# One pre-norm layer on eight cores: attention and feed forward laid out anew around 128-token tiles, with projections placed between attention steps

## The chip, the cores and the metric

The kernel runs on the eight cores of one Trainium2 chip (cores 0 to 3 on one die, 4 to 7 on the other). Every core runs the same program on other data. The metric is the device time of the slowest core in microseconds (us), lower is better. The engines of a core are called PE (TensorE, matrix products), PEld (its weight loads), DVE (VectorE), ACT (ScalarE), POOL (GpSimd) and SP (SyncE, which issues DMAs). Each takes its own instructions in the order in which the program lists them.

## The reference

Four sequences of 4096 tokens, width 2048, go through attention and a feed forward, each with a layer norm ahead of it and its input added behind it. There are 16 query heads and 4 key/value heads of width 128, a rotation of q and k by position, an RMS norm of each head, and a causal softmax.

```python
def _L0_attn_ref(x, wq, wk, wv, wo):          # x: 4 x 4096 x 2048
    q = (x @ wq).reshape(b, t, 16, 128)
    k = (x @ wk).reshape(b, t, 4, 128)
    v = (x @ wv).reshape(b, t, 4, 128)
    q = _rms_norm(_apply_rope(q, cos, sin))
    k = _rms_norm(_apply_rope(k, cos, sin))
    k, v = jnp.repeat(k, 4, axis=2), jnp.repeat(v, 4, axis=2)
    scores = jnp.einsum('bqhd,bkhd->bhqk', q, k) * scale
    probs = jax.nn.softmax(jnp.where(causal, scores, MASK_VAL), axis=-1)
    y = jnp.einsum('bhqk,bkhd->bqhd', probs, v).reshape(b, t, 2048)
    return y @ wo

def _L0_ffn_ref(x, w_gate, w_up, w_down):     # hidden width 8192
    return (silu(x @ w_gate.T) * (x @ w_up.T)) @ w_down.T

x = x + _L0_attn_ref(_layernorm(x), wq, wk, wv, wo)
x = x + _L0_ffn_ref(_layernorm(x), w_gate, w_up, w_down)
```

## The kernel before

Two cores share a sequence. Each owns 2048 of its tokens as queries, in four slots of 512, and keeps K and V of all 4096 tokens in SBUF (kT, V). All activations lie feature-major: 128 features on the partitions, 512 tokens along a row, so that a product of 128 features by 128 outputs by 512 tokens is one matmul. The host hands in x transposed. Each phase is written as one function that lists the instructions of all engines (ctx.op); phases follow each other with barriers. The phases, with their lines:

- ph_kv (L354): K and V of 4096 tokens, and a second time of the 2048 own ones (xkvT has 6144 columns, so that diagonal tiles stand at fixed places). Per group of 512 tokens TensorE also sums x and x squared over the features with a column of ones (L412, L428; ScalarE squares, L422), multiplies a row of means by column sums of the weights as a correction (L479, L500), and sums squares of k (L550). V is scaled and evicted by ScalarE (L508) out of one PSUM tile, ps_V. Beside it wq and wo are cast to bf16 and laid out anew in HBM (L595).
- ph_slots (L686), for each slot: q for 16 heads (q_P, L760), its rotation on DVE (q_R), a square on ScalarE, a sum by TensorE (L791) and a row of norms (q_S), broadcast over partitions by an f32 matmul (q_F through bcastF, L298). Then attention by pairs of heads: for each tile of 128 keys two score matmuls (L853), an exponential on ScalarE over both heads (L880), two matmuls that sum the probabilities into one partition (L894), two that multiply by V (L901). Two tiles are in flight, with no other work of TensorE between them. Row sums are inverted on one partition and broadcast by f32 matmuls (L932, L935). Then the output projection (L982, weights wqb from HBM in two buffers), the residual, and the second layer norm by TensorE sums (L1016, L1020); its result goes to HBM.
- ph_f1 (L1090): ln2T of all 2048 tokens is loaded, then for each of 64 blocks of 128 hidden units 64 matmuls for gate (L1128), 64 for up (L1141), silu on ScalarE (L1150), the product on DVE (L1153), which goes to HBM (scr_gated). Weights wgb and wub come by casting DMAs from POOL in runs of 128 columns; w_down is cast by way of wds into scr_wd.
- ph_f2 (L1190): units of 512 tokens by 1024 output features accumulate over the 64 blocks (L1252) from gld and wdl, which are read back from HBM; DVE adds the residual (L1264).

POOL issues the casting DMAs (f32 in HBM, bf16 in SBUF), SP nearly all others.

## Time and profile before

| | us |
|---|---|
| median of 3 runs (6432.72 to 6470.67) | 6445.3 |
| the profiled execution, slowest core (its span, first to last instruction) | 6516.6 |
| the same execution, spans of the other cores | 6411.6 to 6510.7 |
| PE busy / ACT busy / DVE busy in it | 5296.9 / 1358.0 / 996.7 |

The trace belongs to one execution and shows core 4, its slowest core. Its time is read as the span of the slowest core. "Busy" counts the time in which an engine works on an instruction; matmuls overlap, so the mean duration of one is longer than the distance at which they start. The granted clock is a share of TensorE's full 2.4 GHz; the lower of its two usual levels, 1.2 GHz, is 0.50. "Idle before, releaser" says for how long an engine stood still before a group of instructions and whose end let it go on. Some matmul records are missing, so a count in the trace can lie a few per cent under the program's.

### The profile page before, as it was taken

What the parts mean: (1) busy time and instruction counts of PE and PEld (TensorE: products, weight loads), DVE (VectorE), ACT (ScalarE), POOL (GpSimd) and SP (SyncE); (2) the same over time, 40 slices, a digit from 0 to 9 for tenths busy, and PEclk for the clock granted to TensorE, in tenths of its full rate; (3) what the DMA queues carried; (4) which work ended last, traced back from release to release, by engine and by line L of the source; (5) the groups of instructions that cost most, each with busy time, mean ns of one, the idle gap of its engine ahead of it and who ended that gap; (6) DMA issues with size and microseconds to landing.
All of it is one profiled execution on the core that took longest, in us unless ns stands there. A gap on an engine that the chain in (4) does not pass through costs nothing. (4 is left out here: it accounts for less than half of the span.)

```text
span 6516.6 us, 56637 instructions; the slowest of 8 cores (6411.6 to 6516.6 us)
## 1 busy us (share of the span) xinstructions
PE 5296.9 (81%) x20949; PEld 2035.5 (31%) x21360; DVE 996.7 (15%) x1236; ACT 1358.0 (21%) x1451; POOL 310.0 (5%) x382
## 2 busy tenths in 40 slices
PE   5777767747874788657886299999999998999999
PEld 1222222212221222212222044444444443444444
DVE  1222224114112400033000100000000000000000
ACT  1222213312541266214663000000000000000000
POOL 0000000000000000000000001111110110000000
PEclk8777778777887789768988699999999999999888
DMA  7445412023002200220001466666777775878665
GB/s 108 69 70 88 74 34 52 15 86 83 1 25 89 69 1 1 79 62 29 1 1 54 118 92 95 95 94 94 95 96 97 97 97 96 265 262 270 232 221 174
DMA packets 581435, 599.36 MB, mean 92 GB/s; under 512 B 343601, under 2 KB 454194, under 8 KB 581170
## 3 DMA queue, kind: packets, MB, share of 16 engines
q0 software_dynamic: 346016, 272.65, 27.4%
q1 hardware_dynamic: 235154, 323.06, 15.5%
q8 instruction: 180, 2.95, 0.2%
q14 instruction: 85, 0.70, 0.0%
HBM read 625.02 MB, written 125.83 MB: 115 GB/s over the span
## 5 line engine op out<-in xcount | busy, mean ns | idle before, releaser
L1252 PE MATMUL pDa<-gld,wdl 128*128 128x512 bf16 x4014 | 955.7, 402 | 38.5 <-DMA wdl<-scr_wd 33.1
L1128 PE MATMUL pG<-ln2T,wgb 128*128 128x512 bf16 x4015 | 891.1, 379 | 82.2 <-DMA wub<-wuT 78.0
L1141 PE MATMUL pU<-ln2T,wub 128*128 128x512 bf16 x4013 | 889.6, 379 | 4.4
L880 ACT ACTIVATE probs<-pS,kbb,rsc 128x1024 bf16<-128x1024 f32 (+3 forms) x640 | 729.8, 1140 | 503.5 <-PE pS L853 317.7
L1252 PEld LDWEIGHTS pDa<-gld,wdl 128*128 128x128 bf16 x4096 | 418.5, 102 | 575.7 <-issue 278.6
L1128 PEld LDWEIGHTS pG<-ln2T,wgb 128*128 128x128 bf16 x4096 | 400.8, 98 | 563.6 <-issue 81.2
L1141 PEld LDWEIGHTS pU<-ln2T,wub 128*128 128x128 bf16 x4096 | 401.0, 98 | 483.1
L982 PE MATMUL pY<-lyT,wqb 128*128 128x512 bf16 x1001 | 280.3, 445 | 254.8 <-DMA wqb<-scr_wo 238.6
L1150 ACT ACTIVATE silo<-pG 128x2048 f32<-128x2048 f32 x64 | 120.1, 1877 | 1621.0 <-PE pG L1128 1621.0
L894 PE MATMUL pR<-probs,selb 128*1 128x512 bf16 (+3 forms) x1280 | 381.6, 381 | 92.7 <-ACT probs L880 49.9
L1153 DVE TENSOR_TENSOR gst<-silo,pU 128x2048 bf16<-128x2048 f32 x64 | 146.4, 2288 | 1679.0 <-PE pU L1141 1679.0
L853 PE MATMUL pS<-qT,kT 128*128 128x512 bf16 (+3 forms) x1244 | 384.9, 409 | 15.2 <-issue 7.1
L901 PE MATMUL pY<-probs,V 128*128 128x512 bf16 (+3 forms) x1242 | 376.0, 383 | 6.8 <-issue 6.7
L760 PE MATMUL pS<-xbq,wqb 128*128 128x512 bf16 x992 | 305.3, 473 | 62.4 <-DMA wqb<-scr_wq 21.0
L495 PE MATMUL ps_V<-wvb,xb 128*128 128x512 bf16 x756 | 223.6, 462 | 161.7 <-ACT V L508 161.7
L982 PEld LDWEIGHTS pY<-lyT,wqb 128*128 128x128 bf16 x1024 | 111.6, 111 | 427.8 <-issue 347.6
L474 PE MATMUL ps_K<-xb,wkb 128*128 128x512 bf16 x744 | 201.3, 429 | 4.6 <-ACT rtc L457 4.0
L853 PEld LDWEIGHTS pS<-qT,kT 128*128 128x128 bf16 x1280 | 118.4, 105 | 271.5 <-issue 210.1
L863 DVE TENSOR_TENSOR pS<-pS,trib 128x256 f32<-128x256 f32 x128 | 55.4, 433 | 927.1 <-PE pS L853 920.4
L760 PEld LDWEIGHTS pS<-xbq,wqb 128*128 128x128 bf16 x1024 | 114.9, 117 | 262.1 <-issue 201.4
L1264 DVE TENSOR_TENSOR ost<-pDa,o1t 128x512 f32<-128x512 f32 x64 | 44.3, 692 | 948.4 <-PE pDa L1252 894.2
L894 PEld LDWEIGHTS pR<-probs,selb 128*1 128x1 bf16 x1280 | 58.7, 80 | 374.3 <-issue 371.0
(115 smaller groups left out, 2594.2 us busy)
## 6 DMA issues: line engine op xcount, KB each, us to landing
gld<-scr_gated SPq DMA_DIRECT2D x64, 1024.0 KB, 7.1
wdl<-scr_wd SPq DMA_DIRECT2D x64, 1024.0 KB, 12.3
wdl<-scr_wd POOLq DMA_DIRECT2D x64, 1024.0 KB, 10.6
wgb<-wgT POOLq DMA_DIRECT2D x64, 512.0 KB, 16.2
wub<-wuT POOLq DMA_DIRECT2D x64, 512.0 KB, 22.1
wds<-wdT POOLq DMA_DIRECT2D x64, 512.0 KB, 23.5
scr_wd<-wds SPq DMA_DIRECT2D x64, 512.0 KB, 17.8
scr_gated<-gst SPq DMA_DIRECT2D x64, 512.0 KB, 16.6
```

Source lines behind the costliest of these rows:

```text
L474: ctx.op("tensor", lambda e, kc=kc, pi=pi, dk=dk, xb=xb: e.matmul(ps_K[:, pi * 512:(pi + 1) * 512], wkb[:, dk * KD + kc * 128: dk * KD + ( ...
L495: ctx.op("tensor", lambda e, ts=ts, dk=dk, xb=xb: e.matmul(ps_V[:, 0:KD], xb[:, dk * 512 + ts * 128: dk * 512 + ts * 128 + 128], wvb[:, dk ...
L760: ctx.op("tensor", lambda e, qc=qc, dk=dk, qp=qp, buf=buf: e.matmul(qp, wqb[buf][:, dk * 128:(dk + 1) * 128], xbq[:, dk * 512:(dk + 1) * 512],
L853: noff=noff, g2=g2: e.matmul(pS[g2][:, h * 512 + noff: (h + 1) * 512], kT[:, kv * KEXT + pos * 128: kv * KEXT + (pos + 1) * 128], qT[:, (h ...
L880: rcol=rcol: e.activation(A(probs[g2], noff, [[1024, 128], [512, 2], [1, 512 - noff]]), A(pS[g2], noff, [[1024, 128], [512, 2], [1, 512 - ...
L894: it=it: e.matmul(pR[0:1, h * 512 + noff:h * 512 + 512], onescol, probs[g2][:, h * 512 + noff:(h + 1) * 512], start=(it == 0), stop=(it == ...
L901: pos=pos, it=it: e.matmul(pY[:, h * 512 + noff:(h + 1) * 512], V[:, pos * KD + kv * 128: pos * KD + (kv + 1) * 128], probs[g2][:, h * 512 ...
L982: ctx.op("tensor", lambda e, dk=dk, yf=yf, pO=pO, buf=buf: e.matmul(pO, wqb[buf][:, yf * 128:(yf + 1) * 128], yT[:, yf * 512:(yf + 1) * 51 ...
L1128: ctx.op("tensor", lambda e, dk=dk, gi=gi, buf=buf: e.matmul(pG[:, gi * 512:(gi + 1) * 512], wgb[buf][:, dk * 128:(dk + 1) * 128], ln2T[:, ...
L1141: ctx.op("tensor", lambda e, dk=dk, gi=gi, buf=buf: e.matmul(pU[:, gi * 512:(gi + 1) * 512], wub[buf][:, dk * 128:(dk + 1) * 128], ln2T[:, ...
L1153: ctx.op("vector", lambda e, buf=buf: e.tensor_mul(gst[buf][:, :], silo[:, :], pU[:, :]), waits=[("tm", m_u), ("sm", mk["silu_s"]), (f"d_g ...
L1252: pD=pD: e.matmul(pD[:, dki * 512:(dki + 1) * 512], wdl[buf][:, hci * DSW + dki * 128: hci * DSW + dki * 128 + 128], gld[buf][:, hci * 512 ...
```

## The change

The program is written anew; it computes the same layer. What each core owns becomes 128-token tiles: of every 256 tokens one core has one tile and the other the next, and both hold K and V of all 4096 tokens, each token once. The order of the tiles is a table of the host (core_order).

- **Layout.** Norms, projections and the output are token-major: 128 tokens on the partitions. Layer norms take DVE's bn_stats and one ScalarE pass (ln_norm); the normed tile is turned to feature-major by 16 transposes on TensorE through an identity (ln_tr). A projection unit is 16 matmuls: a 128 by 128 block of normed tokens stands, 512 columns of the weights move (unit). q and k are rotated by two DVE products out of PSUM and an add on POOL, normed by a multiply on POOL, and then transposed in pairs (qk_unit, qk_pair_tr).
- **Attention.** One head at a time; a step takes two tiles of 128 keys for 512 queries (scores, one exponential over both, values two steps later). The sums of probabilities of two steps are four matmuls with 32 columns of ones, each into its own 32 partitions of one bank (sums); at a head's end two matmuls add the strips (totals). All heads of slot j read the chunks 0 to j.
- **Filler.** Projections are generators that yield after every four matmuls. attention() lets them go on before each step by a share of the step's cost in a table of constants (MM, TP), so that K, V and q of the next chunk, the output projection and the second norm of earlier slots are spread over the steps. Only chunk 0's K, V and the first four heads' q stand ahead of all attention.
- **Feed forward.** Two passes of 1024 tokens. gated (64 x 1024 a partition, bf16) and ln2T stay in SBUF. Each pass reads gate, up and down weights from HBM, 192 pieces of 128 x 2048, cast by DMAs from POOL into a ring of six buffers (f_issue). Gate and up take 512 tokens in four runs of 128 (ffn_up); down has gated standing, 512 output columns moving, and accumulates 8 tiles of tokens in the 8 banks (ffn_down). The output projection of slot 3 stands behind the first block of gate and up, the second norm of slots 2 and 3 between later blocks.
- One stream per engine without barriers between phases; HBM keeps x1, y and the second pass's normed tokens.

The core of the diff (old loops shortened to their matmuls):

```diff
-                    for dk in range(DK):
-                        for gi in range(NGRP):
-                            ctx.op("tensor", lambda e, dk=dk, gi=gi, buf=buf: e.matmul(
-                                pG[:, gi * 512:(gi + 1) * 512],
-                                wgb[buf][:, dk * 128:(dk + 1) * 128],
-                                ln2T[:, dk * OWN + gi * 512: dk * OWN + (gi + 1) * 512],
...
+class Filler:
+    def pump(self, ns):
+        self.credit += ns
+        while self.jobs and self.credit > 0:
+            ready, gen, _ = self.jobs[0]
+            if not ready():
+                self.credit = 0.0
+                return
+            try:
+                self.credit -= next(gen)
+            except StopIteration:
+                self.jobs.pop(0)
...
+        def unit(lhs, lhs_tok, b, step=4):
+            for dk in range(16):
+                tok = P.pe(lambda e, dk=dk: e.matmul(
+                    bk(b), lhs(dk), blk[:, dk * 512:(dk + 1) * 512], start=(dk == 0), stop=(dk == 15)),
+                    waits=[toks[dk // w]] + (list(lhs_tok) + b.free if dk == 0 else []), inc=(dk == 15))
+                if dk % step == step - 1:
+                    yield step * MM
...
+        def kv_job(c, evac):
+            for i in range(8):
+                yield from ln_tr(xnt[c, i], xnT[i], evac)
+                for cost in v_unit(c, i):
+                    yield cost
+                    pieces += 1
+                    if pieces == 1 and i + 1 < 8:
+                        xnt[c, i + 1] = ln_norm(xbufs[(i + 1) % 3], xld[c, i + 1])
+            w_done(xnT[7].vtok)
+            for i in range(0, 8, 2):
+                yield from k_pair(c, i)
...
+        def steps_of(j):
+            for h in range(NH):
+                st = [(8 * c + i, 8 * c + i + 1, 0) for c in range(j) for i in (0, 2, 4, 6)]
+                st += [(8 * j + r, 8 * j + 4 + r, 128 * r) for r in range(4)]
...
+            for k, (q, s, i, st, start) in enumerate(jobs):
+                tok = P.pe(lambda e, q=q, s=s, i=i, st=st, start=start, off=off: e.matmul(
+                    bk(bankM, off, 512 - off, 32 * q, 32), st, A(s["pr"].t, 512 * i + off, [[1024, 128], [1, 512 - off]]),
...
+        def attention(j, jobs, on_head):
+            rate = sum(c for _, _, c in jobs) / total
+            for s in steps:
+                fill.pump(rate * cost_of(s))
+                scores(s)
+                live.append(s)
+                if len(live) > 2:
+                    after(live.pop(0))
+            fill.drain()
...
+        attention(0, [(always, q_job(0, 1), QC), (always, kv_pre(1), 2), (always, q_job(0, 2), QC),
+                      (always, q_job(0, 3), QC)] + chunk_jobs(1), lambda h: None)
+        attention(1, [(always, kv_pre(2), 2), (always, q_job(1, 3), QC), (always, o_job(0), 4 * OC)]
+                  + chunk_jobs(2), lambda h: None)
+        attention(2, [(always, kv_pre(3), 2), (always, q_job(2, 3), QC)] + chunk_jobs(3), lambda h: None)
+        attention(3, [(always, q_job(3, 3), QC), (always, o_ln2_job(1, 0), 4 * OC + 4 * L2C),
+                      (always, o_ln2_job(2, 1), 4 * OC + 4 * L2C)], ring_head)
...
+        def ffn_up(b, hc, l2w, extra):
+            for which, bb in ((0, bg), (1, bu)):
+                blk, ld = f_piece()
+                for dk in range(16):
+                    for half in range(2):
+                        tok = P.pe(lambda e, dk=dk, half=half, blk=blk, bb=bb: e.matmul(
+                            bk(bb[half]), blk.t[:, dk * 128:(dk + 1) * 128],
+                            A(ln2T, half * 4 * D + dk * 128, [[8 * D, 128], [D, 4], [1, 128]]),
...
+        def ffn_down(b):
+            for n in range(4):
+                for hg in range(16):
+                    for t in range(8):
+                        for i in range(4):
+                            hc = 4 * hg + i
+                            tok = P.pe(lambda e, i=i, hc=hc, t=t, blk=blk: e.matmul(
+                                bk(banks[t]), A(gated, hc * 1024 + t * 128, [[NHC * 1024, 128], [1, 128]]),
+                                blk.t[:, i * 512:(i + 1) * 512], start=(hc == 0), stop=(hc == 63)),
```

Three places of the order. First TensorE in the middle of a slot's attention before: L853 are scores into pS, L894 sums into pR, L901 values into pY, each row four or two matmuls, with nothing else between.

```order
L853 MATMUL pS<-qT,kT 128x512 x4
L894 MATMUL pR<-probs,selb 1x512 x2
L901 MATMUL pY<-probs,V 128x512 x2
L894 MATMUL pR<-probs,selb 1x512 x2
L901 MATMUL pY<-probs,V 128x512 x2
L853 MATMUL pS<-qT,kT 128x512 x4
```

Now, in the last slot's attention (L660 scores, L681 values, L701 sums of four, L385 a projection's four matmuls, here the output projection from yO):

```order
L385 MATMUL psB<-W_51,yO 128x512 x4
L660 MATMUL psS<-qT,kT 128x512 x2
L681 MATMUL psB<-probs_53,V 128x512 x2
L385 MATMUL psB<-W_51,yO 128x512 x4
L660 MATMUL psS<-qT,kT 128x512 x2
L681 MATMUL psB<-probs_54,V 128x512 x2
L701 MATMUL psB<-probs_53,cbs 32x512 x2
L701 MATMUL psB<-probs_54,cbs 32x512 x2
L660 MATMUL psS<-qT,kT 128x512 x2
```

Values now stand two steps behind their scores, the sums of two steps stand together, and a projection's matmuls stand in between.

Second, TensorE at the start. Before, a group of 512 tokens begins with sums over features (L412, L428), a row turned to a column (L451), and then K (L474) and its correction (L479):

```order
L412 MATMUL ps_a<-xb,selb 1x512 x16
L428 MATMUL ps_b<-xsq,selb 1x512 x16
L451 MATMUL ps_rt<-cst,row_r 128x1 x4
L474 MATMUL ps_K<-xb,wkb 128x512 x16
L479 MATMUL ps_K<-negm,kcolsb 128x512
```

Now a tile of 128 normed tokens is transposed (L351) and multiplied by wv (L385), tile by tile, then K with the transposes of k in pairs (L465):

```order
L351 MATMUL psS<-cbs,xn 128x128 x16
L385 MATMUL psB<-W_51,ln2T 128x512 x16
L351 MATMUL psS<-cbs,xn 128x128 x16
L385 MATMUL psB<-W_51,ln2T 128x512 x16
L385 MATMUL psB<-W_52,ln2T 128x512 x48
L465 MATMUL psS<-cbs,qk_68 128x128 x4
L465 MATMUL psS<-cbs,qk_69 128x128 x4
```

The sums and corrections are gone, transposes stand in their place, and each waits for ScalarE's normed tile.

Third, POOL's queue in the feed forward. Before, three casting DMAs per block of hidden units, the third for w_down's way through HBM:

```order
L1101 DMA wgb<-wgT 128x16x128
L1106 DMA wub<-wuT 128x16x128
L1112 DMA wds<-wdT 128x2048
L1101 DMA wgb<-wgT 128x16x128
L1106 DMA wub<-wuT 128x16x128
```

Now the ring of six, one piece after the other (wf_70 to wf_75), here for w_down:

```order
L817 DMA wf_70<-wd 128x2048
L817 DMA wf_71<-wd 128x2048
L817 DMA wf_72<-wd 128x2048
L817 DMA wf_73<-wd 128x2048
L817 DMA wf_74<-wd 128x2048
```

Each DMA waits on POOL for TensorE's last matmul of the piece that lay in its buffer, six pieces ahead; POOL has nothing else to do there.

## Rows read from the trace of the kernel before

**Rows 1.** The page's slices: 40 equal parts of the span, tenths.

```profile
PE   5777767747874788657886299999999998999999
PEclk8777778777887789768988699999999999999888
```

**Rows 2.** Windows by stage, core 4: length; PE, PEld, DVE, ACT, POOL busy; clock, DMA, GB/s.

```profile
0.00:917.00 917.00, 625.01 (x2300) 233.72 (x2336) 208.29 (x192) 202.03 (x305) 33.71 (x51) 0.80 0.45 73
917.00:3671.00 2754.00, 1955.09 (x6607) 581.34 (x6736) 576.48 (x885) 1034.55 (x1081) 38.48 (x68) 0.80 0.15 43
3671.00:3749.00 78.00, 0.32 (x1) 0.06 (x2) 21.30 (x31) 0.00 (x0) 5.71 (x6) 0.50 0.65 157
3749.00:5519.00 1770.00, 1760.80 (x8028) 801.80 (x8192) 144.12 (x63) 121.41 (x65) 177.00 (x186) 1.00 0.69 94
5519.00:5567.00 48.00, 15.23 (x62) 6.54 (x64) 2.29 (x1) 0.00 (x0) 4.80 (x6) 0.73 0.85 273
...
6000.00:6516.00 516.00, 509.81 (x1997) 216.24 (x2035) 24.21 (x35) 0.00 (x0) 25.15 (x33) 0.85 0.64 214
```

**Rows 3.** Groups by line: operation, count | busy us, mean ns | idle before, releaser.

```profile
L982 PE MATMUL pY<-lyT,wqb 128*128 128x512 bf16 x1001 | 280.3, 445 | 254.8 <-DMA wqb<-scr_wo 238.6 <-DVE lyT L943 14.6 <-issue 0.9
L495 PE MATMUL ps_V<-wvb,xb 128*128 128x512 bf16 x756 | 223.6, 462 | 161.7 <-ACT V L508 161.7
...
L1264 DVE TENSOR_TENSOR ost<-pDa,o1t 128x512 f32<-128x512 f32 x64 | 44.3, 692 | 948.4 <-PE pDa L1252 894.2 <-DMA outT<-ost 52.6
```

**Rows 4.** Timeline in slot 3's attention: start, us, engine, operation [idle before, releaser].

```profile
3099.82 1.20 ACT L880 ACTIVATE probs<-pS,kbb,rsc 128x1024 bf16<-128x1024 f32 x1 [0.40 <-PE pY L901]
...
3100.56 1.20 PE L853 MATMUL pS<-qT,kT 128*128 128x512 bf16 x4
...
3101.36 1.20 ACT L880 ACTIVATE probs<-pS,kbb,rsc 128x1024 bf16<-128x1024 f32 x1 [0.34 <-PE pS L853]
...
3101.68 0.59 PE L894 MATMUL pR<-probs,selb 128*1 128x512 bf16 x2
...
3102.21 0.60 PE L901 MATMUL pY<-probs,V 128*128 128x512 bf16 x2
...
3102.74 0.59 PE L894 MATMUL pR<-probs,selb 128*1 128x512 bf16 x2
...
3103.71 1.20 PE L853 MATMUL pS<-qT,kT 128*128 128x512 bf16 x4
```

**Rows 5.** Timeline of TensorE in slot 0's q projection.

```profile
971.26 0.38 PE L791 MATMUL pS<-xsq,selb 128*1 128x512 bf16 x1 [1.73 <-ACT xsq L788]
971.57 1.12 PE L298 MATMUL pY<-rowr,onesrf_s 1*128 1x512 f32 x2
972.62 1.05 PE L740 MATMUL pR<-wqb,selb 128*1 128x128 bf16 x16
973.61 5.29 PE L760 MATMUL pS<-xbq,wqb 128*128 128x512 bf16 x16
```

**Rows 6.** Windows of the feed forward: first core 0 in gate and up, then core 5 in down.

```profile
4500.00:5500.00 1000.00, 1000.00 (x4635) 453.38 (x4634) 82.33 (x36) 69.45 (x37) 99.92 (x105) 1.00 0.66 94
...
6250.00:6400.00 150.00, 150.00 (x584) 62.62 (x582) 5.54 (x8) 0.00 (x0) 6.74 (x9) 0.83 0.66 228
```

**Rows 7.** Spans and mean granted clock by core.

```profile
core 0: 6433.8 us, clock 0.878
...
core 4: 6516.6 us, clock 0.866
```

**Rows 8.** Window of the first weight loads, core 4, while the casting queue is full.

```profile
20.00:40.00 20.00, 0.71 (x2) 0.29 (x3) 0.00 (x0) 0.00 (x0) 0.00 (x0) 1.00 1.15 165
```

**Rows 9.** DMA issues: queue, count, KB each, median us from issue to landing.

```profile
wds<-wdT POOLq DMA_DIRECT2D x64, 512.0 KB, 23.5
...
outT<-ost SPq DMA_DIRECT2D x64, 256.0 KB, 3.8
```

**Rows 10.** Groups by line: the silu, the only ScalarE pass of 2048 columns.

```profile
L1150 ACT ACTIVATE silo<-pG 128x2048 f32<-128x2048 f32 x64 | 120.1, 1877 | 1621.0 <-PE pG L1128 1621.0
```

More of the change, by code:

```diff
@@ L141, in op @@
             if fn is not None:
[L142 removed]
+                instr = fn(eng)
                 if inc is not None:
                     instr.then_inc(self.sems[inc], n)
[L145 to L154 removed]
```

1875 lines of the change are left out of this document (721 added, 1154 removed).

## The prediction

> **What bounds the kernel now.** I read the busy slices first, then the windows by stage, then the lines, then the timeline inside a stage. The slices [rows 1] show two halves: up to slice 22 TensorE is busy six or seven tenths at a granted clock of 0.7 to 0.8, after it nine tenths and more at 0.9 to 1.0. The windows [rows 2] give the stages: K/V projection to 917 us, the four slots (q projection, attention, output projection, second norm) to 3671, the load of ln2T to 3749, gate and up to 5519, a seam to 5567, down to the end. Gate and up run at the chip's dense rate: core 0 begins 4635 matmuls of 512 columns in 1000 us [rows 6], 215.7 ns each, at clock 1.00 (2.4 GHz). So the feed forward can give back almost nothing, and everything before 3749 us is where time lies. Counted from the code, that part holds about 8020 matmuls' worth of 512 columns (1632 for K and V over 6144 tokens with their rank-1 corrections, 576 for sums over features, 1088 for q, 1024 for the output, 3552 in attention, 150 small) or 1730 us at the dense rate, and 128 broadcasts in f32 at 1.12 us for the two records of one [rows 5], 145 us. That is 1875 us of work in 3749: a density of 0.50. Where the other half goes is in the rows: the q projection stops twice per head for a square, a row of norms and a broadcast [rows 5]; V waits 161.7 us for its own eviction, since it has one bank; the output projection waits 238.6 us for weights [rows 3]; in attention TensorE and ScalarE hand over to each other, 3.15 us for two steps of 12 matmuls (2.59 us dense), ScalarE idle 0.34 and 0.40 us before its exponentials [rows 4].
>
> **What goes.** The 2048 duplicated tokens (512 matmuls), all sums over features by TensorE (576), rank-1 corrections, f32 broadcasts, a part of the masked key columns, the two seams (78 and 48 us, rows 2), the round trip of gated and w_down through HBM. No stall that goes counts by itself: what is left is a new stream, so I sum that stream.
>
> **What TensorE then has to do**, at 215.7 ns per 512 columns. Feed forward: still 64 x 2 x 16 x 4 + 4096 = 12288, 2650 us. Projections: V and K of 4096 tokens 1024, q 1024, output 1024, together 3072, 663 us. Scores and values: per head 4j+4 steps, of which four are diagonal with widths 512, 384, 256, 128; over 16 heads and four slots 384 full and 256 diagonal steps, 544 full ones' worth, by 4, 2176 matmuls, 469 us. Totals over the four strips: 128, 28 us. The feed forward's moving operand is now read in four runs of 128 columns; every moving row before is one run of 512. I cost this at nothing, since the columns are the same, and leave the rest to the range.
>
> Two kinds have no row of their own. **Transposes**, 768 of normed tokens and 384 of q and k, 128 columns each. The nearest row is 16 matmuls of 128 moving columns in 0.99 us from start to start [rows 5], 62 ns each: 71 us. From above, a quarter-width matmul that overlaps nothing costs no more than the 0.38 us of a single 512 wide one [rows 5], 438 us; none can cost less than nothing. I take 71, as that row has the same moving width. The Trainium skill says (TensorE: Matmul & The Clock Gate, Part 4: PE-mode transpose) that a transpose inside a kernel took about 275 ns. No run here shows one; by the page the term would be 317 us, 246 more.
>
> **Sums of probabilities**: 1312 matmuls with 32 output columns, 1120 full ones' worth. A narrow stationary alone buys nothing: in attention the one-column sums take 0.53 us for two, as the 128-column values do, and those 0.53 against 0.43 also show that a change between narrow and wide costs about 0.1 us [rows 4]. If the four strips of a pair run one after another they cost 242 us, if all at once 60. No row is near either, so I take the middle, 151. The 320 changes in and out add 320 x 2 x 0.1 = 64 us, which no other work hides. TensorE's stream is then 2650 + 663 + 469 + 28 + 71 + 151 + 64 = 4096 us.
>
> **What lies on the path beside it.** (1) Start: the first token tile and the norm come before the first transpose; a 2 MB weight lands in about 12.5 us at the 165 GB/s that the queue reaches when it is full [rows 8], and the norm needs four statistics at about 0.69 us like any 512 columns on DVE [rows 3] and a 2048-wide pass of 1.88 us on ScalarE [rows 10]: 20 us. (2) The first eight tiles have no attention to fill with. Each norm can start only behind the eviction of the tile ahead and ends ahead of the next transposes: 1.0 + 2.8 + 0.3 + 0.5 + 1.9 + transposes 1.0 + six handovers at an estimated 0.2 = 8.7 us against 16 x 0.2157 + 1.0 = 4.4 of TensorE: 8 x 4.3 = 35 us. (3) Each pair of k or q tiles is transposed one unit (3.45 us) behind its last matmul, and square, two rotations, POOL's add and multiply take about 5.5 us (POOL taken at 1.2 us a pass, between DVE's 0.69 and twice that; no row has one). In the opening that is 6 pairs x 2 us = 12; in the first attention a unit is stretched by a quarter, 16 pairs x 1.2 = 20. (4) The same norm chain in the first two attentions: 5.5 us and 6.9 us per tile there, 8 x 3 + 8 x 1.2 = 34. (5) Ends of heads and bursts: the next head's values wait for one eviction of bank A on DVE, and a 1.9 us norm on ScalarE delays exponentials of 1.2; 15 us in each of four attentions, 60. ScalarE stays under TensorE in the last: 192 x 1.26 + 64 x 0.9 + 60 = 360 us against some 410. (6) Output projection of slot 3 waits for y to be stored and read back, 16 us, of which one feed forward unit (13.8) hides the most; eight column blocks whose last adds wait for a store and a load of 3.8 us each [rows 9] lose about 1 each; the last add and store about 10: together 30. Sum 20 + 35 + 12 + 20 + 34 + 60 + 30 = 211.
>
> POOL's queue: a weight block's issue waits for TensorE's last matmul of the block two ahead, and norms of q and k stand behind it; those need still later matmuls, so nobody waits for it. Its block needs 12.5 us at 165 GB/s and has 17.7 us in the first attention, its tightest place: no cost.
>
> **Forecast** 4096 + 211 = 4307, say **4300 us**: 1480 to 1560 before the feed forward, about 2750 for it. The sum is made of dense rates, so it stands for a core whose clock holds. In the profiled execution core 0, whose clock held, spans 6433.8 us and core 4, which fell to 0.85 for the last 516 us [rows 2, 7], 6516.6; the median of the timed runs is 6445.3. So such a sum is read as the time itself; a late fall as on core 4 adds about 80 us.
>
> **Rivals.** (A) The clock does not hold. Core 5 shows what that costs: 584 matmuls in 150 us at 0.83, 257 ns each [rows 6]; over the whole stream 4096 x 257/215.7 + 211 = 5090. For it: 4000 us of dense work without the loose first half, and two cores fell after 2270 us of it. Against it: cores 4 and 0, one of each die, held 1.00 in gate and up, core 4 through 1770 us [rows 2, 6]. The Trainium skill (TensorE: Matmul & The Clock Gate, Part 1) has a peak-current limiter that takes a whole die to 13/16 of the clock while three or more of its cores run dense matmuls; by that the whole kernel would run near the lower rate. By that rule gate and up would not show 1.00 with eight cores at work, as they do. (B) Casts bound the feed forward: 384 pieces of 1 MB f32 must land at 6.9 us each. Gate and up land 192 in 1770 us, 9.2 us each, without TensorE waiting; were that their limit, 384 x 9.2 + 1550 = 5080. The full queue's 165 GB/s [rows 8] would be 3.2 us a piece, so I hold this unlikely. (C) Filler does not fill: TensorE takes its queue in order, and if the old density of 0.50 held for the 1446 us of work outside the feed forward, 1446/0.5 + 2690 = 5580. Half way is 4850. (D) Transposes do not stream: at the bound of 0.38 us they add 367 us, 4670; half way 4490. (E) **Slower than before**: the ring of six buffers does not overlap its loads, so that each piece waits out its landing, 23.5 us for w_down's today [rows 9]; 384 x 23.5 + 1550 = 10570. It decides from (6445 - 1550)/384 = 12.7 us a piece; that figure of 23.5 is of three pieces queued together, so it is no time of one alone. (F) The change does not do what it says: a product that is still computed twice. The row order of TensorE shows 3072 projection matmuls and 12288 of the feed forward, so I give it none.
>
> **Chances.** Forecast with its unknowns (4060 to 4480) 65%; A in full 7%, A for part of the run (4400 to 4700) 8%; B 4%; C half or worse 6%; D 7%; E 2%; below 4060 1%. The low end is the sum with strips at once (-91), no loss at pairs and head ends (-92) and switching halved (-32), about 4090, less a little. The high end takes in D, partial A, and strips in series (+91) with stalls doubled: 4700. Left out are A, B, C, E and the low rest, 20%. Faster by over 0.5% (what a measurement here can tell from no change): 0.97; within: 0.01; slower: 0.02, which is E.
>
> **What would show it.** Attention begins near 150 us; windows there show TensorE at 0.9 or more and clock 1.00; the feed forward spans about 2750 us at 215 ns a start; transposes come 62 ns apart; the four narrow sums start within one matmul of each other or 216 ns apart; the queue's DMA share is near half in the feed forward. Wrong would be: a clock under 1.00 in dense stretches (A), TensorE waiting for wf (B, E), idle before transposes or scores worth over 200 us (C).

## The result and the profile after

On the chip the changed kernel took 0.7241 of the time before, 95% interval 0.7195 to 0.7286: 4658 to 4681 us, beside 6433 to 6471. A second set of runs of both gave 0.7251 (0.7227 to 0.7276). The median over all seven runs is 4901.04 us, above the ranges of the prediction, because in four of them the granted clock of one die or both stood near 0.81 for a part of the run or all of it (the forecast's rival A); the ratios, and the times and medians below, are of runs or cores without such a stretch. So the direction and most of the size were right, and the likeliest value, 4300, was some 360 us too low. The times lie above the forecast with its own unknowns (4060 to 4480, to which it gave 65%) and just inside the wider bound of 4700. That bound was made of slow transposes, a lower clock for a part of the run, and strips in series with stalls doubled. Of these only the doubled stalls are in these times; that the wider bound holds them is in part luck. This section and the experiments are about these 360.

I read core 0 of the profiled execution after; [rows 7] have the spans of before:

```profile
core 0: 4636.5 us, clock 0.959
```

Windows by stage: the first load, the opening (projections of eight token tiles), the four attentions with their filler, gate and up of the first half with the last output projection, and the rest of the feed forward. The columns are those of [rows 2].

```profile
0.00:20.00 20.00, 0.00 (x0) 0.00 (x0) 2.90 (x6) 3.52 (x4) 5.63 (x14) 1.00 0.87 188
20.00:154.00 134.00, 102.51 (x516) 47.95 (x517) 51.67 (x92) 44.68 (x75) 29.82 (x28) 0.89 0.59 128
154.00:465.00 311.00, 233.65 (x1318) 107.84 (x1317) 158.47 (x284) 116.64 (x220) 98.83 (x93) 0.92 0.36 80
465.00:920.00 455.00, 337.73 (x1788) 148.41 (x1787) 147.27 (x276) 174.37 (x264) 87.69 (x86) 0.87 0.40 97
920.00:1311.00 391.00, 337.59 (x1922) 142.85 (x1921) 138.60 (x260) 234.51 (x328) 81.87 (x76) 0.96 0.25 60
1311.00:1807.00 496.00, 418.73 (x2300) 171.17 (x2298) 116.82 (x226) 276.77 (x326) 43.74 (x49) 0.94 0.43 107
1807.00:2804.00 997.00, 957.25 (x4483) 434.62 (x4484) 120.04 (x143) 109.30 (x107) 70.51 (x132) 0.98 0.52 98
2804.00:4636.00 1832.00, 1781.17 (x8193) 803.08 (x8191) 123.42 (x129) 65.54 (x64) 132.56 (x251) 0.99 0.51 93
```

Attention begins at 154 us, as forecast (150). The feed forward begins at 1807 in place of 1480 to 1560 and takes 2829 in place of 2750. The loss lies before 1807 us, the most in the second attention. The rows show both of its parts: TensorE idle (455 - 338 = 117 us there), and a granted clock of 0.87. A mean of 0.87 between levels 1.0 and 0.5 is 2 x 0.13 x 455 = 118 us at 1.2 GHz in that stage.

For whom TensorE waits, on core 0 over the whole kernel (us in total, times, longest):

```profile
PE psB L385 <- DVE xr L606: 74.1, 22, 11.2
PE psS L351 <- ACT xn L330: 51.4, 13, 20.7
PE psS L465 <- POOL qk L447: 51.3, 22, 22.0
PE psB L385 <- DMA yO<-scr_y: 33.1, 3, 20.8
PE psB L385 <- DVE t2a L433: 33.0, 22, 3.2
PE psS L660 <- ACT probs L666: 28.0, 27, 4.6
PE psB L924 <- DVE ob L932: 23.6, 8, 4.8
...
PE psB L924 <- DVE xr L932: 19.3, 4, 7.5
...
PE psB L681 <- DVE ysb L708: 17.1, 13, 5.6
```

L385 is a projection unit, L606 the output projection's residual add, L351 and L465 the transposes, L330 and L447 the norms ahead of them, L924 and L932 the last product and its residual add, L708 the eviction of a head's values. All waits together are 458 us, 374 of them before 1807.

**The books.** By the measured rows the dense work is 4009 us: the forecast's 4096, less 87, since sums and their changes cost 128 (experiment 5) and not 215. With 458 us of idle time and 120 lost at half clock (381 us at that level, 142 of them idle, half of what is left) that is 4587 of 4636. Of the 49 that remain, the transposes make up at most 23 (they keep TensorE busy for 94 us, shown below, where the forecast took 71); I have no row for the rest. The forecast had 4096 + 211 and nothing for the clock.

**One wait, followed back.** The longest wait in an attention ends at 489 us. Timelines of core 0, one engine after another: TensorE, POOL, ScalarE, VectorE, the sync queue:

```profile
489.38 0.58 PE L465 MATMUL psS<-cbs,qk 128*128 128x128 bf16 x4 [22.01 <-POOL qk L447]
...
488.19 1.04 POOL L447 TENSOR_TENSOR qk<-xr,small 128x512 bf16<-128x512 f32 x1 [21.84 <-ACT small L446]
...
484.41 0.29 ACT L326 ACTIVATE small<-small,cfs 128x1 f32<-128x1 f32 x1 [20.82 <-DVE small L325]
...
487.41 0.28 ACT L445 ACTIVATE small<-small,cfs 128x4 f32<-128x4 f32 x1
487.79 0.21 ACT L446 ACTIVATE small<-small 128x4 f32<-128x4 f32 x1
...
481.48 2.47 DVE L320 BATCH_NORM_STATS2 small<-xt 128x6 f32<-128x512 f32 x4 [17.14 <-DMA xt<-xin]
...
450.69 16.05 SPq L730 DMA_DIRECT2D scr_y<-yst  x2
466.83 0.55 SPq L310 DMA_DIRECT2D xt<-xin  x1
```

Read from below: the next chunk's first tile (1 MB) is asked for at 466.8 us, behind stores of y in the sync queue, and its norm is written directly behind that load. So ScalarE's small step L326 stands from 463 to 484 for VectorE's statistics, which wait for the DMA. The q tile's own small step, L445, needs nothing of this, but stands behind it in ScalarE's row; POOL waits for it, and TensorE for POOL. What the profile names as the releaser (POOL) is not the cause; a load is, three rows away.

### The profile page after: what moved, and what is told of

It reads as the page before. It is cut to its first block, busy times and chain, and to the rows that moved or that the text cites. A ratio compares the mean times of both kernels' runs of the same rounds, so it can differ in the third digit from the quotient of the medians.

```text
span 4899.5 us, 51429 instructions; the slowest of 8 cores (4618.8 to 4899.5 us)
## 1 busy us (share of the span) xinstructions
PE 4435.6 (91%) x20512; PEld 1918.1 (39%) x20512; DVE 859.0 (18%) x1416; ACT 1025.5 (21%) x1386; POOL 550.4 (11%) x728
## 4 chain that ended last, share of the span: by engine, by line
PE 78%; DMA 9%; DVE 5%; ACT 4%; issue 3%; POOL 1%; SPq 0%; DVEq 0%; ACTq 0%; POOLq 0%
PE psB L864 20%; PE psS L864 20%; PE psB L385 10%; PE psS L924 9%; PE psB L924 9%; DMA xr<-xin 4%; PE psS L660 4%; PE psB L681 3%; ACT probs L666 2%; PE psB L701 1%; DVE small L320 1%; DMA out<-ob 1%; PE psS L351 1%; DMA xt<-xin 1%; ACT sq L431 1%
## 5 line engine op out<-in xcount | busy, mean ns | idle before, releaser
L864 PE MATMUL psB<-ln2T,wf 128*128 128x512 bf16 x4096 | 984.5, 406 | 0.0
L864 PE MATMUL psS<-ln2T,wf 128*128 128x512 bf16 x4096 | 984.0, 406 | 0.0
L666 ACT ACTIVATE probs<-psS 128x1024 bf16<-128x1024 f32 (+3 forms) x640 | 562.4, 894 | 657.2 <-PE psS L660 655.9
L864 PEld LDWEIGHTS psB<-ln2T,wf 128*128 128x128 bf16 x4096 | 422.0, 103 | 551.8 <-issue 295.3
L864 PEld LDWEIGHTS psS<-ln2T,wf 128*128 128x128 bf16 x4096 | 421.1, 103 | 550.0 <-issue 290.4
L385 PE MATMUL psB<-W,ln2T 128*128 128x512 bf16 x1984 | 522.8, 405 | 86.5 <-DVE t2a L433 33.0
L924 PE MATMUL psB<-wf,gated 128*128 128x512 bf16 x2048 | 516.7, 410 | 31.8 <-DVE ob L932 20.2
L924 PE MATMUL psS<-wf,gated 128*128 128x512 bf16 x2048 | 518.3, 412 | 0.0
L660 PE MATMUL psS<-qT,kT 128*128 128x512 bf16 (+3 forms) x1280 | 357.4, 362 | 52.8 <-ACT probs L666 27.1
L681 PE MATMUL psB<-probs,V 128*128 128x512 bf16 (+3 forms) x1280 | 353.7, 360 | 30.1 <-DVE ysb L708 16.3
L385 PE MATMUL psB<-W,yO 128*128 128x512 bf16 x1024 | 267.7, 399 | 106.4 <-DVE xr L606 73.9
L874 ACT ACTIVATE silo<-psS 128x1024 f32<-128x1024 f32 x64 | 65.5, 1024 | 1349.2 <-PE psS L864 1349.2
L924 PEld LDWEIGHTS psB<-wf,gated 128*128 128x128 bf16 x2048 | 211.4, 104 | 313.7 <-issue 195.0
L924 PEld LDWEIGHTS psS<-wf,gated 128*128 128x128 bf16 x2048 | 213.5, 104 | 284.9 <-issue 166.8
L385 PEld LDWEIGHTS psB<-W,ln2T 128*128 128x128 bf16 x1984 | 188.2, 102 | 335.7 <-issue 172.9
L874 ACT ACTIVATE silo<-psB 128x1024 f32<-128x1024 f32 x64 | 65.5, 1024 | 903.7 <-PE psB L864 903.6
L660 PEld LDWEIGHTS psS<-qT,kT 128*128 128x128 bf16 x1280 | 119.1, 101 | 212.9 <-issue 103.6
L681 PEld LDWEIGHTS psB<-probs,V 128*128 128x128 bf16 x1280 | 125.0, 101 | 167.6 <-issue 60.5
L385 PEld LDWEIGHTS psB<-W,yO 128*128 128x128 bf16 x1024 | 95.3, 101 | 238.3 <-issue 152.2
```

The source lines that it names most:

```text
L385: tok = P.pe(lambda e, dk=dk: e.matmul(bk(b), lhs(dk), blk[:, dk * 512:(dk + 1) * 512], start=(dk == 0), stop=(dk == 15)), waits=[toks[dk ...
L660: tok = P.pe(lambda e, i=i, tile=tile: e.matmul(bk(bb[i], off, w), A(kT, kv * T + tile * 128, [[NKV * T, 128], [1, 128]]), A(qT, h * 512 + ...
L666: x = P.act(lambda e: e.activation(p2, A(psS, bb[0].off + off, [[2048, 128], [512, 2], [1, w]]), AF.Exp, scale=SQRT128), waits=[tok] + pr. ...
L681: tok = P.pe(lambda e, i=i, tile=tile: e.matmul(bk(bankA, off, w), A(V, tile * 512 + kv * 128, [[32 * 512, 128], [1, 128]]), A(pr.t, 512 * ...
L864: tok = P.pe(lambda e, dk=dk, half=half, blk=blk, bb=bb: e.matmul(bk(bb[half]), blk.t[:, dk * 128:(dk + 1) * 128], A(ln2T, half * 4 * D + ...
L874: a = P.act(lambda e: e.activation(silo.t[:, :], A(bg[0].t, bg[0].off, [[2048, 128], [1, 1024]]), AF.Silu), waits=[gt] + silo.free)
```

## The experiments

Within one kernel the cores differ by some 60 us. I compare medians of the cores' spans: 4638 us for the changed kernel (12 cores in two profiled executions, 4614 to 4681); rows are of one core. The second of these executions is a run of its own:

> The changed kernel once more, beside the others on one chip: core 0 spans 4636 us where its clock holds, and the undisturbed times are 4658 to 4681. Every theory expects the same here, within 0.5%.

Its core 0 spans 4637.5 us, and its runs take 4665 to 4682.

**1. The residual loads.**

```diff
-    x = xr[xr_n[0] % 2]              # load at the unit's start, behind the last store
+    x = bufs[u % 4]                  # xs (slot 0) or tq + xr
     ...unit...
+    res(u + 2)                       # load two units ahead, before this unit's store
```

> Edit: the output projection's residual tiles get four buffers in place of two (for slot 0 in the idle half of the normed tokens, later in the rotation tables' place), and each load is issued two units ahead of its use and ahead of the store that blocked it. In the changed kernel core 0's TensorE idles 74.1 us behind the residual add (22 times), and for 35 to 40 us more its clock stands at half after such pauses. Theory (the loads' late issue on the in-order sync queue is the cause, and the clock's fall after each pause is part of its price): waits behind the residual add fall from 74 to under 15 us, and the span falls by 60 to 110 us, more than the waits alone explain (about 4560 of 4636 on core 0). Rival 1 (the wait only changes place: the filler is paced by ScalarE or by the y tile, so TensorE will wait there instead): the waits go, but the span falls by less than 25. Rival 2 (the clock's fall has another cause than the pauses): the span falls by the waits that go and no more, 55 to 65, with the time at half clock unchanged.

Median span 4556, 82 less; runs of 4575 to 4585 us. Waits behind this add fell from 74.1 us to 22, all waits from 458 to 399, time at half clock from 381 to 295. The windows of the second and fourth attention on core 0:

```profile
462.00:886.00 424.00, 326.05 (x1771) 147.55 (x1805) 152.28 (x285) 177.79 (x269) 87.16 (x85) 0.90 0.47 108
1287.00:1732.00 445.00, 389.21 (x2166) 162.93 (x2209) 113.79 (x219) 264.27 (x310) 39.51 (x46) 0.95 0.46 115
```

424 and 445 us in place of 455 and 496. The span fell by more than the 60 us of waits that went, as the theory has it; neither rival holds. The waits themselves ended above the 15 expected. The edit changes three things at once: four buffers, loads two units ahead, and loads ahead of the store. That late loads are the cause is shown; which of the three mends them is not.

**2. The first tile's load, a job ahead of its norm.**

```diff
-    (always, kv_pre(2), 2), (always, q_job(1, 3), QC), ...   # load and norm together
+    (always, kv_pre(2), 1), (always, q_job(1, 3), QC), (always, kv_nm(2), 1), ...
```

> Edit: the load of the next chunk's first token tile is issued at the head of an attention, and its norm is put one projection job later (now both stand back to back). In the changed kernel at 467 to 489 us TensorE stands for 22.0 us before a q transpose; POOL's multiply waits for ScalarE's small norm, which stands in ScalarE's row behind a layer norm, which waits for VectorE's statistics, which wait for a 1 MB load issued at 466.8. Theory (one late load passes through three in-order queues to TensorE): the 22 us wait goes, with part of the 6.8 us one at 179, and the waits before pair transposes fall from 51 to about 25 us on core 0; with the clock that falls behind such a pause the span falls by 25 to 45 us. Rival (the q pair's chain through POOL itself is too slow, 5 us and more behind every pair): the long wait goes but others of its kind stay or grow, the sum of waits before pair transposes stays above 40, and the span falls by less than 15.

The 22 us wait is gone:

```profile
PE psS L465 <- POOL qk L447: 30.2, 21, 6.8
...
PE psS L351 <- ACT xn L330: 64.6, 15, 20.2
```

The cause of that wait is shown, but the gain was smaller than expected: median 4622 (cores 4 to 7), 16 less, no more than the difference between the dies in one execution of one kernel. The second row says why. In the third attention no other job stands between the late norm and the transposes that need it, so 9.3 us came back there, and waits in all stayed at 460 us. The 6.8 us at the start of the first attention stayed too.

**3. Eight residual buffers at the end of the feed forward.**

```diff
-    o = ob[ob_n[0] % 6]        # tiles 6 and 7 wait for the stores of 0 and 1
+    o = ob[ob_n[0] % 8]
```

> Edit: the feed forward's last stage has eight residual buffers for its eight token tiles in place of six, so that all loads are issued a group ahead and none waits for a store. In the changed kernel TensorE waits 42.9 us on core 0 at the eight column-block ends, behind adds that wait for the loads of the seventh and eighth tile, and the clock stands at half for 50 us there. Theory (the loads are late because two of eight wait for a buffer): the waits at the block ends fall from 43 to under 8 us, half-clock time to under 15, and the span falls by 45 to 65. Rival (the ends are bound by the eight adds themselves, 0.86 us each behind 0.86 us of matmuls): waits stay above 20 and the span falls by less than 25.

Median 4581, 57 less. The window of the whole second part on core 0:

```profile
2809.00:4580.00 1771.00, 1763.62 (x8110) 801.27 (x8189) 123.58 (x129) 65.54 (x64) 132.47 (x251) 1.00 0.53 96
```

No wait of TensorE is left in it, and the clock is 1.00: 1768 us from its first matmul to its end, for 8192 matmuls, where 8192 x 0.2157 = 1767. 43 us of waits went and 57 us of time; most of the difference is the clock, which stood at half for 50 us there before.

**4. What a pause costs.** No part of the computation is changed; copies on VectorE hold TensorE up.

```diff
+    for _ in range(LEN.get((b, hc), 0)):      # 1, 5 or 12 copies behind a step
+        stop[0] = P.dve(lambda e: e.tensor_copy(dst, src_), waits=...)
     ...
-    waits=[ld] + l2w + bb[half].free
+    waits=[ld, stop[0]] + l2w + bb[half].free
```

> Price of a pause of TensorE measured by itself: in gate and up, where TensorE otherwise runs dense at clock 1.00 with 13.8 us for each of the 64 steps, the first matmul of a step waits for a chain of copies on VectorE that begins behind the step ahead. In the first pass 32 steps have one copy (a pause of about 2.3 us), in the second pass 24 steps have five (about 5) and 24 have twelve (about 10). Theory (the granted clock falls to half behind a pause, and the work behind it runs at half for some microseconds): the steps lose more than the pause; the long pauses cost 2 to 5 us more than they last, and half-clock time appears in these stretches only; short ones cost little or nothing more than they last. Rival (the clock falls in attention because of narrow or short matmuls, transposes and changes, not because of pauses): clock stays 1.00 through these dense steps and each costs its length to 0.3 us.

Windows from the end of the first pause to the end of the last on core 0: 31, 23 and 23 steps with one, five and twelve copies:

```profile
2283.05:2810.23 527.18, 465.05 (x1984) 200.00 (x1985) 48.31 (x62) 31.78 (x31) 32.86 (x62) 0.94 0.37 62
3523.90:3993.54 469.64, 374.40 (x1473) 154.78 (x1474) 75.19 (x138) 23.58 (x23) 24.39 (x46) 0.85 0.31 52
4073.11:4622.47 549.36, 368.48 (x1473) 153.58 (x1474) 143.86 (x299) 23.59 (x23) 24.38 (x46) 0.86 0.27 44
```

A step takes 17.0, 20.4 and 23.9 us; without a pause it takes 64 x 0.2157 = 13.8. The waits in these stretches are 64.1 us for 32, 99.8 for 24 and 188.7 for 24, so 2.0, 4.2 and 7.9 us each. So a pause of 2.0 us costs 3.2, one of 4.2 costs 6.6, one of 7.9 costs 10.1: beyond its length 1.2, 2.5 and 2.2 us. Wide matmuls stand on both sides of each pause, so the fall of the clock needs no narrow work; that rival fell. The short pauses cost more than "little or nothing". The Trainium skill (TensorE: Matmul & The Clock Gate, Part 1: HAM oscillation) prices such falls at half the time spent at the lower level. The first stretch agrees: 2 x 0.06 x 17.0 = 2.0 us a step, half of it 1.0, beside 1.2 measured; behind longer pauses a part of the low time lies in the pause itself (37 of 145 us and 61 of 157), and half of what is left, 2.3 and 2.1 us a step, again stands beside 2.5 and 2.2 measured.

**5. The four narrow sums one after another.**

```diff
-    bk(bankM, off, 512 - off, 32 * q, 32), st, ...
+    bk(bankM, off, 512 - off, 0, 32), st, ...
```

> Edit: the four narrow sums of a pair of steps (32 output columns each) all go to one strip of 32 rows of the bank, and the totals read that strip alone. In the changed kernel four of 512 columns to four strips take 0.40 us together. Theory (the strips run at once, which is why the sums cost some 137 us with their changes instead of the 215 that the forecast allowed): one after another they need 1120 x 0.2157 = 242 us in place of about 75 to 110, so the span rises by 100 to 170 us, spread over the four attentions by their number of steps, and the four take about 0.9 us. Rival (the four wait for the exponentials anyway, and the gain of running at once lies in idle time): they show 0.9 us but the span rises by less than 40.

The sums and the projection behind them, in the third attention, of the changed kernel and then of this one:

```profile
1136.50 0.40 PE L701 MATMUL psB<-probs,cbs 128*32 128x512 bf16 x4
1136.83 1.04 PE L385 MATMUL psB<-W,ln2T 128*128 128x512 bf16 x4
```

```profile
1181.08 1.04 PE L695 MATMUL psB<-probs,cbs 128*32 128x512 bf16 x4
1182.04 1.04 PE L385 MATMUL psB<-W,ln2T 128*128 128x512 bf16 x4
```

0.33 us from start to start in place of 0.96, with one change of width in each; with the change ahead of it a full block of four costs 0.43, and the 320 blocks (192 of them full) 128 us. The median rose to 4730 (cores 2 to 7), by 93, a little under the 100 expected, and the rival's 40 is excluded. Measured from a block's start to the next matmul's, the stream grew by 0.64 us in each of the 192 full blocks, 122 us, and by 46 in the 128 narrower ones, but waits fell from 458 to 403 and half-clock time from 381 to 302. A slower stream gives late engines time: of 168 us of added work little more than half reached the span.

**6. No interleaving.** Jobs run ahead of or behind each attention.

```diff
+    for _, g, _ in jobs[:MUST[j]]:  # drained ahead of the attention
+        ...
-    fill.pump(rate * cost_of(s))
+    fill.pump(0.0)
```

> Edit: the interleaving is undone. The projection jobs that an attention needs run ahead of it, the other jobs behind it, and nothing runs between its steps; all products stay the same. Theory (filler hides ScalarE's exponentials, the norm chains and the projections' evictions behind one another): attention alone is paced by ScalarE, some 640 steps of 0.9 to 1.3 us or 700 us against 600 of TensorE's work, and the jobs alone pay the opening's 4.3 us for each of 24 token tiles (103 us) and the full chain at each pair; with the clock that falls in the gaps the span rises by 200 to 500 us. Rival (filler hardly fills, the third rival of the forecast: TensorE waits just as long with it as without): the span rises by less than 60, or falls.

Median 4756, only 118 more (96 on core 0), between the two expectations. TensorE's waits on core 0:

```profile
PE psB L385 <- DVE xr L606: 144.5, 36, 12.5
PE psS L465 <- POOL qk L447: 111.1, 48, 6.9
PE psS L351 <- ACT xn L330: 79.0, 26, 20.7
...
PE psS L660 <- ACT probs L666: 18.8, 60, 0.4
```

I had expected attention alone to be paced by ScalarE. It is not: scores waited for exponentials 18.8 us in all, 60 times. Two steps of lookahead are enough for that here. What filler hides are the projections' own chains (pairs 51 to 111 us, residuals 74 to 145, norms 51 to 79).

**7. The edits together**, with y of slot 2 loaded in four parts, two feed-forward units ahead of the last output projection, and the second tile of the third chunk loaded early.

```diff
+    if j == 1 and n == 3:
+        y_part(2, t, [b.ptok])     # y of slot 2, as soon as these tokens are done
...
+    ffn_up(0, 1, l2w, [y_last])
     for _ in o_job(3):
```

> Edits together: four residual buffers with loads two units ahead; first token tile's load a job ahead of its norm, with the norm of the last chunk in the middle of a projection job; eight residual buffers in the last stage; the y tile of slot 2 loaded in four parts, each as soon as the last unit of slot 1 on these tokens is done; two feed-forward units in place of one ahead of the last output projection; the second token tile of the third chunk loaded early into a free half of the normed tokens. Theory (these waits and the clock behind them are most of what the forecast lacked, and they add up): 103 + 24 + 56 from the single runs, some 35 for the y tile and 25 for the early tile, so core 0 spans about 4400 (4370 to 4430), TensorE waits under 250 us in all and its half-clock time is under 200. Rival (the waits are fungible: as one goes, the next late engine or queue takes its place): the gains add to less than two thirds, span above 4480.

Median 4440 (cores 4 to 7, 4424 to 4449), 198 less; the best run is 4455 us. Waits of TensorE on core 4, 315 us in all, with 182 us at half clock:

```profile
PE psS L352 <- ACT xn L331: 57.6, 14, 20.6
PE psS L701 <- ACT probs L707: 35.5, 27, 6.1
PE psB L386 <- DVE t2a L434: 33.4, 22, 3.2
PE psS L466 <- POOL qk L448: 30.5, 21, 6.8
```

Of the 243 us expected, 198 came. But the 103, 24 and 56 in it are differences of core 0 alone; with the medians of the single runs (82, 16 and 57) the sum is 215, and the 35 and 25 in it are estimates that no run took by themselves. So the waits are largely separate, but not wholly: waits for exponentials rose from 28 to 36. Waits stayed above the 250 expected. By the same books: 4009 + 315 + 72 = 4396 of 4424 on that core.

**8 and 10. The opening.** Two attempts on top of 7 to shorten its norm chain: first a second buffer for the normed tile, then statistics issued a tile earlier.

```diff
+    xnt[c, i + 1] = ln_norm(..., (xn, xnp)[(i + 1) % 2])   # 8: ahead of the transposes of tile i
     yield from ln_tr(xnt[c, i], xnT[i], evac, ...)
```

```diff
+    late = ln_stats(xbufs[(i + 1) % 3], xld[c, i + 1])     # 10: statistics ahead,
     yield from ln_tr(xnt[c, i], xnT[i], evac)
+    xnt[c, i + 1] = late()                                 #     the wide pass behind
```

> Edit on top of all those together (e7_all): in the opening, where no attention runs, the normed tokens alternate between two buffers, so that the norm of a tile starts ahead of the transposes of the tile before it and not behind them. In that kernel the opening lasts 131 us on the core that kept its clock, 57 us of it idle, 33 of these before transposes behind the norm (20.6 of them the start). Theory (the forecast's second step: the norm waits for the transposes ahead because of one buffer): the opening shortens by 15 to 30 us, waits behind the norm in it fall to the start's 21 and little more, and the span falls from 4424 to about 4400. Rival (statistics, norm and eviction on VectorE and ScalarE are the limit of a tile there): the opening shortens by less than 6 us.

> Edit on top of all those together (e7_all), in the opening alone: the statistics of a tile with the small operations on ScalarE are issued ahead of the transposes of the tile before it, and only the 2.09 us pass that writes the normed tile stays behind them. With a second normed buffer instead (e8_open) the opening grew by 10 us, as that pass then stood ahead of the eviction on ScalarE (TensorE waited for it six times, 21.5 us). Theory (the order in ScalarE's row decides; statistics on VectorE of 2.5 us are what the chain has to spare): the opening falls from 131 to 105 to 120 us, its waits behind the norm to 21 and little more, and the span to about 4405 (4390 to 4420). Rival (VectorE with statistics and eviction, 4.3 us a tile against 4.4 of TensorE, is the limit, and evictions now come behind the statistics): the opening stays within 6 us of 131.

Both missed. With the second buffer the opening grew from 131 to 142 us; ScalarE's timeline on core 0 shows the wide pass L333 ahead of the eviction L358 that TensorE waits for:

```profile
31.29 2.09 ACT L333 ACTIVATE xn<-xtB,small 128x2048 bf16<-128x2048 f32 x1 [0.41 <-DVE small L331]
33.30 1.00 ACT L358 ACTIVATE ln2T<-psS 128x1024 bf16<-128x1024 bf16 x1
```

With the statistics ahead it stayed at 131, and VectorE's timeline shows a limit that neither theory had:

```profile
35.07 2.47 DVE L321 BATCH_NORM_STATS2 small<-xt 128x6 f32<-128x512 f32 x4 [3.37 <-DMA xt<-xin]
...
45.13 2.47 DVE L321 BATCH_NORM_STATS2 small<-xtA 128x6 f32<-128x512 f32 x4 [5.65 <-DMA xtA<-xin]
```

The statistics wait for the token tile itself: beside the weight blocks its 1 MB lands a median of 14.9 to 21.2 us after its issue in the changed kernel's opening. Three buffers do not cover that; this is a reading of the timeline, and no run tests it. Both kernels keep the gain of 7 (medians 4450 and, on cores 0 to 3, 4439; ratios 0.6921, 0.6905 to 0.6936, and 0.6887, 0.6840 to 0.6933). On one chip the first of them stood beside the changed kernel's 0.7251: 4.5% faster than it.

**9. Transposes twice.**

```diff
-    for i in range(8):
+    for i in list(range(8)) * 2:
```

> Edit on the changed kernel: each of the 768 transposes of normed tokens is done twice, the second over the first. It doubles one term of the sum. Theory (transposes of 128 columns stream at about 62 ns, as the forecast took them from matmuls of that width): the span rises by 768 x 62 ns = 48 us, within 30 to 70. Rival 1 (the fourth rival of the forecast: a transpose costs some 275 to 380 ns): 211 to 290 us more. Rival 2 (they lie in the waits for the eviction or the norm): less than 20 us more.

Median 4664 (cores 4 to 7), 26 more (35 beside these cores in the changed kernel's second profile). That excludes 211 and more; between 48 and "less than 20" the span alone does not decide, as two dies can differ by 25 in one execution. The group in the trace of core 6 does:

```profile
L351 PE MATMUL psS<-cbs,xn 128*128 128x128 bf16 x1536 | 109.1, 234 | 69.7 <-ACT xn L330 52.6 <-ACT probs L666 17.0
```

TensorE is busy with these transposes for 109 us in place of 60: 49 more for 768, 64 ns each, as the theory has it. A part of it did not reach the span, as in 5.

**11. No interleaving, on kernel 7.**

> The interleaving undone once more, now on the kernel with those edits together (e7_all); on the changed kernel undoing it cost 96 us only. Theory (there the filler's gain was partly eaten by waits that it brought into the attention, through the late loads; with these mended, the filler is worth more): the span rises from 4424 by 130 to 220 us, with waits of pair transposes (111 us without filler) and of the norm chains as the largest. Rival (ScalarE's exponentials keep up without filler, and waits in the projections cost the same wherever they run, so filler hides only the pairs and the norm): the span rises by 60 to 110 again, and less than 25 us of waits before scores are behind the exponentials.

The edit is that of experiment 6. Median 4605 (cores 2 to 7), 166 more than with interleaving. Waits on core 2:

```profile
PE psS L466 <- POOL qk L448: 107.0, 48, 6.9
PE psB L386 <- DVE tq L644: 91.5, 9, 17.0
PE psS L352 <- ACT xn L331: 78.5, 24, 21.0
...
PE psS L701 <- ACT probs L707: 18.9, 60, 0.4
```

So filler is worth more on this kernel, 166 us and not 118, as the theory said; the rival is right that ScalarE keeps up (18.9 us). Why it is worth more is not separated: the residual adds, which the theory had not named, wait 116 us here without filler (91.5 behind tq, the rest behind xs and xr).

## Why the prediction was right or wrong

**The sum of TensorE's stream (4096) held.** TensorE was busy 4169 us; without the 120 lost at half clock that is 4049. A window in the second half's gate and up on core 0:

```profile
3400.00:4100.00 700.00, 700.00 (x3245) 317.40 (x3244) 61.05 (x50) 52.23 (x51) 53.34 (x101) 1.00 0.47 77
```

These are 3245 matmuls in 700 us, 215.7 ns each, so reading the moving operand in four runs costs nothing. Transposes come near what was taken; the groups of the 768 for normed tokens and of the 384 for q and k, on core 0:

```profile
L351 PE MATMUL psS<-cbs,xn 128*128 128x128 bf16 x768 | 60.1, 235 | 69.5 <-ACT xn L330 51.4 <-ACT probs L666 18.0
L465 PE MATMUL psS<-cbs,qk 128*128 128x128 bf16 x384 | 33.7, 221 | 51.7 <-POOL qk L447 51.3 <-ACT probs L666 0.4
```

They keep TensorE busy for 60 and 34 us, 94 in place of 71. The Trainium skill (TensorE: Matmul & The Clock Gate, Part 4: PE-mode transpose) has 275 ns for one. One takes 235 ns here from its start to its end, not far from that; but they overlap, 78 ns of TensorE's time each in the first row, so the figure is no price in a stream, and rival D falls. Sums with their changes were the middle of two bounds, 151 + 64; they are at the low bound (60 + 64), 128, as the four strips run at once (experiment 5).

**"What lies on the path beside it" failed, and it is the step that counts: 211 us forecast, 458 idle and 120 lost at half clock measured.** By its parts:

- (1) start 20: 20.7. (2) opening 35: 18.7 beside the start. Its chain was right, but it overlaps more than I let it; with the statistics moved ahead, the tile's load is the next limit (experiment 10). (3) pairs in the opening 12: 12.2; in the first attention 20: 14.8.
- (4) the norm chain in the first two attentions, 34 (its own 8.7, 5.5 and 6.9 us make 40): 22.
- (5) ends of heads and bursts of ScalarE, 60: the kinds that I meant came to 45, 17 us behind the eviction of values and 28 behind exponentials. Evictions on VectorE that hold one of two projection banks had no term (33 us behind the rotation alone).
- (6) gave 30 us to the output projection of slot 3, the column-block ends and the tail together. The ends alone were 43 us of waits and 57 us of time (experiment 3). I had seen that the adds wait for a store and a load, took 1 us each, and forgot that two of eight tiles must go through that wait one behind the other. The y tile of slot 2, with 20.8 us, had no term at all; that of slot 3 was waited for 11.8 us, where the forecast's 16 us, for which no row stood, left 2.
- The residual tiles of the filler's output projections had no term either: 74 us of waits and 82 of time (experiment 1). They were put at nothing without a reason: I costed TensorE's units and never followed the sync queue past them, where a load stands behind the store of the unit before. "POOL's queue: nobody waits for it" was argued in the same manner; the queue where that argument fails is SP's.
- The clock. The sum "is made of dense rates" and took a pause at its length. Experiment 4 prices 4 to 8 us of pause at over 2 us more, and experiments 1 and 3 gave back 22 and 14 us beyond their waits.
- What stays open: with the edits of experiment 7 the kernel stands at 4440, 133 us above 4307. On its core 4 the idle time is 104 over the forecast and 72 are lost at half clock, less the 87 of the sums; the rest has no row.

**Rivals.** A: cores 0 to 3 held 1.00 in the dense stretches, and the loss here came from falls to half behind pauses, not from a lower dense rate. B and E: pieces of weights land 5.2 us after their issue (median, core 5), and TensorE never waited for them:

```profile
wf<-wg POOLq DMA_DIRECT2D x128, 512.0 KB, 5.2
```

C: filler did not fail, but its full form (a density of one half) and mine (nearly all filled) were both wrong: before 1807 us TensorE was busy 1430 us, 0.79 of the time, and 0.74 without what the half clock cost. So this was the rival with a part of the truth, though not by the sign that I gave for it: idle time before transposes and scores came to 173 us, under the 200, and more of it, 192, stood before projection units. Its "half way" of 4850 was also a slip: the mean of 4307 and 5580 is 4944. F: none.

## What to carry to other kernels

Where one engine's stream is packed, list every load that the stream's units need, and ask in which queue it is issued and what stands ahead of it there; a store ahead of a load in one queue can be a wait. A load and its consumer written back to back are a wait in every engine whose row the consumer's chain runs through, and the engine that the profile names as the releaser can be two rows from the cause. Price a pause of TensorE of 2 to 8 us, as measured here, at its length and one to two and a half microseconds more, and count buffers for a burst, not for the mean.

## What was not expected of the hardware

- A pause of 2.0 us in otherwise dense work already costs 1.2 us beyond its length, one of 7.9 no more beyond it than one of 4.2 (2.2 and 2.5).
- Four 32-column sums of 512 to four strips take 0.33 us to the next matmul's start, 0.96 to one strip.
- Work added to a stream with waits costs less than its length: 168 us of sums cost 93, and 49 us of transposes 26 to 35.
